# Wide units for 6 to 30, with one side bank for experts and output and one for the wide group

## The diff under test

All units from 6 to 30 are wide, those with an expert or a piece of output too. Experts and the output of side 0 use one side bank for everything, the wide group the other. A piece of an expert therefore waits for VectorE's read of the piece just before it; until now it mostly waited for that of two before. The first pass of a wide unit waits until the wide group of the unit before it has been copied out. The steps at which passes and operations stand in a unit stay as they were.

```diff
+        side_bank, wide_bank = x_bank
...
             def pe_expert(pe, e, pair_e, par, w):
...
-                bank = x_bank[w % 2]
                 if w == 0:
                     pe.wait_ge(fc_in[par], (pair_e + 1) * 64)
-                pe.wait_ge(x_read, e * EI + (X0 + w - 1 if w else X0))
+                pe.wait_ge(x_read, e * EI + (X0 + w))
...
-                    if w == 2:
-                        pe.wait_ge(x_read, e * EI + (X0 + 2))
-                    ins = nc.tensor.matmul(bank[:, 0:HC], e_w1[par][:, f * P:(f + 1) * P], e_xT[:, half * HC:(half + 1) * HC],
+                    ins = nc.tensor.matmul(side_bank[:, 0:HC], e_w1[par][:, f * P:(f + 1) * P], e_xT[:, half * HC:(half + 1) * HC],
                                            start=True, stop=True)
...
             def pe_pass(pe, u, i, final):
...
-                bank = x_bank[u % 2]
                 if (i, final) == (0, 0):
                     pe.wait_ge(wide_staged, 2 * (WIDE_BEFORE[u] + 1))
-                    pe.wait_ge(pv_copied, (u - 1) * GROUPS + 2)
-                    pe.wait_ge(x_read, X0 if u < EU else XO)
+                    pe.wait_ge(pv_copied, u * GROUPS + 2)
+                    pe.wait_ge(x_read, X0)
...
-            KINDS = ([FIRST, NORM, SIDE, ROUTE, QKV, QKV] + [WIDE] * (EU - 7) + [PLAIN] + [EXPERT] * E
-                     + [WIDE] * (UNITS - 3 - EU - E) + [PLAIN] + [FINAL] * 2)
+            KINDS = ([FIRST, NORM, SIDE, ROUTE, QKV, QKV] + [PLAIN] * (EU - 6) + [EXPERT] * E
+                     + [PLAIN] * (UNITS - 2 - EU - E) + [FINAL] * 2)
...
+            WIDES = [u < UNITS - 1 and k in (PLAIN, EXPERT, FINAL) for u, k in enumerate(KINDS)]
```

More of the change, by code:

```diff
@@ L959, in pe_expert @@
                     return
-                bank = x_bank[w % 2]
                 if w == 0:
                     pe.wait_ge(fc_in[par], (pair_e + 1) * 64)
-                pe.wait_ge(x_read, e * EI + (X0 + w - 1 if w else X0))
+                pe.wait_ge(x_read, e * EI + (X0 + w))
                 if w < 2:
                     for t in range(w * TB, min(CT, (w + 1) * TB)):
-                        ins = nc.tensor.transpose(bank[:, (t % TB) * P:(t % TB + 1) * P], e_x[par][:, t, :], ident[:, :])
+                        ins = nc.tensor.transpose(side_bank[:, (t % TB) * P:(t % TB + 1) * P], e_x[par][:, t, :], ident[:, :])
                 elif w < 2 + 2 * FCH:
                     f, half = (w - 2) // 2, (w - 2) % 2
-                    if w == 2:
-                        pe.wait_ge(x_read, e * EI + (X0 + 2))
-                    ins = nc.tensor.matmul(bank[:, 0:HC], e_w1[par][:, f * P:(f + 1) * P], e_xT[:, half * HC:(half + 1) * HC],
+                    ins = nc.tensor.matmul(side_bank[:, 0:HC], e_w1[par][:, f * P:(f + 1) * P], e_xT[:, half * HC:(half + 1) * HC],
                                            start=True, stop=True)
@@ L974, in pe_expert @@
                     t = w - 2 - 2 * FCH
-                    if t == 0:
-                        pe.wait_ge(x_read, e * EI + (X0 + 2 + 2 * FCH))
                     for f in range(FCH):
-                        ins = nc.tensor.matmul(bank[:, 0:D], e_h[:, f, t * P:(t + 1) * P], e_w2[par][:, f, :], start=f == 0, stop=f == FCH - 1)
+                        ins = nc.tensor.matmul(side_bank[:, 0:D], e_h[:, f, t * P:(t + 1) * P], e_w2[par][:, f, :], start=f == 0, stop=f == FCH - 1)
                 ins.then_inc(x_made, 1)
@@ L987, in dve_expert @@
                     t0, t1 = w * TB, min(CT, (w + 1) * TB)
-                    ins = nc.vector.tensor_copy(e_xT[:, t0 * P:t1 * P], bank[:, 0:(t1 - t0) * P])
+                    ins = nc.vector.tensor_copy(e_xT[:, t0 * P:t1 * P], side_bank[:, 0:(t1 - t0) * P])
                 elif w < 2 + 2 * FCH:
                     f, half = (w - 2) // 2, (w - 2) % 2
-                    ins = nc.vector.tensor_scalar(e_h[:, f, half * HC:(half + 1) * HC], bank[:, 0:HC],
+                    ins = nc.vector.tensor_scalar(e_h[:, f, half * HC:(half + 1) * HC], side_bank[:, 0:HC],
                                                   b1_s[:, :, :].rearrange("p e f -> p (e f)")[:, ds(e * FCH + f, 1)], 0.0, ALU.add, ALU.max)
@@ L996, in dve_expert @@
                         dve.wait_ge(fc_out, e * 16 + 16)
-                    ins = nc.vector.tensor_tensor(e_o[:, t, :], bank[:, 0:D], e_b2[par][:, :], ALU.add)
+                    ins = nc.vector.tensor_tensor(e_o[:, t, :], side_bank[:, 0:D], e_b2[par][:, :], ALU.add)
                 ins.then_inc(x_read, 1)
@@ L1038, in pe_output @@
                     for q in range(TB):
-                        ins = nc.tensor.transpose(x_bank[0][:, q * P:(q + 1) * P], hv[:, n * TB + q, :], ident[:, :])
+                        ins = nc.tensor.transpose(side_bank[:, q * P:(q + 1) * P], hv[:, n * TB + q, :], ident[:, :])
                     ins.then_inc(x_made, 1)
@@ L1044, in pe_output @@
                         k = slice(0, D if n < NQ_SIDE else OUT_ROWS)
-                        ins = nc.tensor.matmul(x_bank[1][:, q * D:(q + 1) * D], hT0[k, q * P:(q + 1) * P], wo_s[k, :], start=True, stop=True)
+                        ins = nc.tensor.matmul(side_bank[:, q * D:(q + 1) * D], hT0[k, q * P:(q + 1) * P], wo_s[k, :], start=True, stop=True)
                     ins.then_inc(x_made, 1)
@@ L1052, in dve_output @@
                     dve.wait_ge(base_ready, CHUNKS)
-                    nc.vector.tensor_copy(hT0, x_bank[0][:, :]).then_inc(x_read, 1)
+                    nc.vector.tensor_copy(hT0, side_bank[:, :]).then_inc(x_read, 1)
                 if w == 2:
@@ L1056, in dve_output @@
                     b = base[:, n * TB:(n + 1) * TB, :]
-                    nc.vector.tensor_tensor(b, b, x_bank[1][:, :].rearrange("p (t d) -> p t d", d=D), ALU.add).then_inc(x_read, 1)
+                    nc.vector.tensor_tensor(b, b, side_bank[:, :].rearrange("p (t d) -> p t d", d=D), ALU.add).then_inc(x_read, 1)
             ov = out.rearrange("b (t p) d -> p (b t) d", p=P)
@@ L1233, in pe_pass @@
                 for kt in range(tiles):
-                    ins = wide_product(pe, bank, w, half, kt, V, lambda j, blk: source[:, (j * tiles + kt) * SEQ:(j * tiles + kt + 1) * SEQ],
+                    ins = wide_product(pe, wide_bank, w, half, kt, V, lambda j, blk: source[:, (j * tiles + kt) * SEQ:(j * tiles + kt + 1) * SEQ],
                                        opens=(i, final, kt) == (0, 0, 0), closes=bool(last and kt == tiles - 1))
@@ L1243, in pe_rest @@
                     half, kt = divmod(c, QT)
-                    ins = wide_product(pe, x_bank[u % 2], w, half, kt, Vst[u % 2],
+                    ins = wide_product(pe, wide_bank, w, half, kt, Vst[u % 2],
                                        lambda j, blk: Pr[long_no(u, w) % RING][:, blk * SEQ:(blk + 1) * SEQ])
@@ L1259, in dve_wide @@
                         dve.wait_ge(sc_read, scores_read(u))
-                        if KINDS[u - 1] == WIDE:
+                        if WIDES[u - 1]:
                             dve.wait_ge(pass_done, passes)
@@ L1280, in dve_wide @@
                         dve.wait_ge(pass_done, passes + 2 * i)
-                    elif KINDS[u - 1] == WIDE:
+                    elif WIDES[u - 1]:
                         dve.wait_ge(whole_done, WHOLE_BEFORE[u])
@@ L1345, in dve_products @@
                 dve.wait_ge(turned, u * GROUPS + q + 1)
-                bank = x_bank[u % 2] if q == GROUPS - 1 and KINDS[u] == WIDE else pv_bank[q % 2]
+                bank = wide_bank if q == GROUPS - 1 and WIDES[u] else pv_bank[q % 2]
                 nc.vector.tensor_scalar(pv_s[q % 2][:, :], bank[:, :], row_scale[:, q:q + 1], None, ALU.mult).then_inc(pv_copied, 1)
@@ L1416, in act_step @@
                     act.wait_ge(pv_done, 2 + LONG[n - RING] + 1)
-                if w == W - 2 and KINDS[u] == WIDE:
+                if w == W - 2 and WIDES[u]:
                     to, blocks = (t[:, :].rearrange("p (j b k) -> p j b k", j=GR, k=SEQ)[:, :, PIECES[-1][2]:, :] for t in (Pr[n % RING], T[par]))
@@ L1484, in attention_and_experts @@
             EU = 2 * EPAIR
-            FIRST, NORM, SIDE, ROUTE, QKV, PLAIN, EXPERT, FINAL, WIDE = range(9)
-            KINDS = ([FIRST, NORM, SIDE, ROUTE, QKV, QKV] + [WIDE] * (EU - 7) + [PLAIN] + [EXPERT] * E
-                     + [WIDE] * (UNITS - 3 - EU - E) + [PLAIN] + [FINAL] * 2)
-            D_CHUNKS = [{FIRST: 0, NORM: 3, SIDE: 3, ROUTE: 3, QKV: 3, PLAIN: 4, EXPERT: 4, FINAL: 4, WIDE: 4}[k] for k in KINDS]
+            FIRST, NORM, SIDE, ROUTE, QKV, PLAIN, EXPERT, FINAL = range(8)
+            KINDS = ([FIRST, NORM, SIDE, ROUTE, QKV, QKV] + [PLAIN] * (EU - 6) + [EXPERT] * E
+                     + [PLAIN] * (UNITS - 2 - EU - E) + [FINAL] * 2)
+            D_CHUNKS = [{FIRST: 0, NORM: 3, SIDE: 3, ROUTE: 3, QKV: 3, PLAIN: 4, EXPERT: 4, FINAL: 4}[k] for k in KINDS]
+            WIDES = [u < UNITS - 1 and k in (PLAIN, EXPERT, FINAL) for u, k in enumerate(KINDS)]
             def before(counts):
@@ L1497, in attention_and_experts @@
```

(16 more changed lines are left out.)

## The computation

```python
x = L0_attn_x
xn = _layernorm(x, axis=-1)
x = x + _L0_attn_ref(xn, ...) + _L0_ffn_ref(xn, ...)

# attention: 16 heads of 8; 16 channels wl, each with its own factors and softmax
Qw = Q * m; Kw = K * m                              # m = cos(phase) of this channel, per head
scores = jnp.einsum('bhqd,bhkd->bhqk', Qw, Kw) * SCALE
scores = scores * jnp.cos(KERR * scores * scores)
attn = jax.nn.softmax(scores, axis=-1)
acc = acc + jnp.einsum('bhqk,bhkd->bhqd', attn, V) * iw

# experts: top-1 of 8, capacity 640 tokens, hidden 512
h = jax.nn.relu(jnp.einsum('ecd,edh->ech', dispatch, w1) + b1[:, None, :])
expert_out = jnp.einsum('ech,ehd->ecd', h, w2) + b2[:, None, :]
```

## Baseline

| | before |
|---|---|
| median of 3 runs | 1753.26 us (1751.32, 1753.26, 1753.58) |
| span of the profiled execution | 1750.7 us |
| ScalarE (ACT) busy | 1698.0 us, 97% |
| VectorE (DVE) busy | 1550.4 us, 89% |
| TensorE (PE) busy | 1522.2 us, 87% |
| share of the chain that ended last | ACT 75%, PE 17%, DVE 3% |

### Its profile

One profiled execution on the slowest core, in us unless ns is written; L12 is line 12 of the kernel. 1 busy time (PEld: TensorE's weight loads), 2 busy tenths in 40 slices (PEclk: granted clock), 3 DMA queues, 4 the chain that ended last, 5 costly groups with the idle time before them and its releaser, 6 DMA issues.

```text
span 1750.7 us, 47054 instructions
## 1 busy us (share of the span) xinstructions
PE 1522.2 (87%) x20688; PEld 967.7 (55%) x20688; DVE 1550.4 (89%) x2310; ACT 1698.0 (97%) x517; POOL 215.0 (12%) x246
## 2 busy tenths in 40 slices
PE   6888888888888899999999988888888888888888
PEld 3454554555555566666666655555555555555555
DVE  5569799999988999999999998899999888998797
ACT  4899999999999999999999999999999999999996
POOL 4406000122110000000000000244430000000000
PEclk8999999999999999999999999999999999999999
DMA  3300000110001111011110000000000000000010
GB/s 123 101 15 16 15 3 32 53 53 24 26 9 36 36 44 43 16 31 44 44 44 23 14 11 16 24 26 26 26 9 16 15 15 15 16 10 7 2 28 26
DMA packets 45826, 49.70 MB, mean 28 GB/s; under 512 B 7564, under 2 KB 38324, under 8 KB 45620
## 3 DMA queue, kind: packets, MB, share of 16 engines
q1 hardware_dynamic: 42176, 42.11, 7.8%
q0 software_dynamic: 2048, 4.20, 0.8%
q10 hardware_dynamic: 1396, 0.33, 0.1%
HBM read 30.50 MB, written 15.73 MB: 26 GB/s over the span
## 4 chain that ended last, share of the span: by engine, by line
ACT 75%; PE 17%; DVE 3%; issue 3%; DMA 1%; SPq 0%; POOL 0%; DVEq 0%
ACT Pr L1426 73%; PE bank L1204 10%; PE bank L978 2%; ACT Pr L1419 2%; PE bank_b L1381 1%; PE bank L1354 1%; PE bank L1135 0%; DVE negmax L1125 0%; DVE T L1141 0%; DMA base<-in_L_attn_x_dram 0%; PE bank L1119 0%; PE bank L586 0%; PE bank L502 0%; PE bank L621 0%; PE bank L561 0%
## 5 line engine op out<-in xcount | busy, mean ns | idle before, releaser
L1426 ACT ACTIVATE Pr<-T 128x4096 f32<-128x4096 f32 x463 | 1628.5, 3604 | 13.6 <-PE bank L1204 12.7
L1204 PE MATMUL bank<-Pr,Vst 128*32 128x256 f32 x14912 | 904.0, 382 | 187.6 <-ACT Pr L1426 103.3
L1204 PEld LDWEIGHTS bank<-Pr,Vst 128*32 128x32 f32 x14912 | 498.6, 110 | 474.7 <-issue 272.8
L1125 DVE TENSOR_REDUCE negmax<-bank 128x2 f32<-128x512 f32 x248 | 159.1, 683 | 56.9 <-PE bank L1119 56.5
L1141 DVE COPY T<-bank 128x512 f32<-128x512 f32 x248 | 168.9, 684 | 21.1 <-PE bank L1135 19.1
L1381 PE MATMUL bank_b<-terms,ident 128*128 128x128 f32 x992 | 143.9, 278 | 1.1 <-DVE terms L1366 1.1
L1347 DVE TENSOR_SCALAR pv_s<-bank,row_scale 128x512 f32<-128x512 f32 x192 | 142.2, 741 | 0.9 <-PE bank L1204 0.8
L1381 PEld LDWEIGHTS bank_b<-terms,ident 128*128 128x128 f32 x992 | 126.0, 191 | 12.3 <-issue 8.6
L1354 PE MATMUL bank<-ident,pv_s 128*128 128x128 f32 x768 | 117.3, 275 | 3.4 <-DVE pv_s L1347 3.3
L1362 DVE RECIPROCAL rsum<-bank 128x48 f32<-128x48 f32 (+1 forms) x192 | 79.9, 416 | 36.0 <-PE bank L1354 35.7
L1366 DVE TENSOR_TENSOR terms<-bank,rsum 128x384 f32<-128x384 f32 (+1 forms) x192 | 98.5, 513 | 6.6
(11 more groups left out here) (249 smaller groups left out, 1388.3 us busy)
## 6 DMA issues: line engine op xcount, KB each, us to landing
Ks<-qk_parts SPq DMA_DIRECT2D x30, 288.0 KB
Qs<-qk_parts SPq DMA_DIRECT2D x90, 96.0 KB
qk_parts<-work SPq DMA_DIRECT2D x12, 384.0 KB, 3.0
work<-in_L_ffn_w_dram SPq DMA_DIRECT2D x16, 256.0 KB, 3.8
dispatched<-d_both SPq DMA_DIRECT2D x5, 512.0 KB, 6.3
region<-dispatched SPq DMA_DIRECT2D x8, 320.0 KB, 3.8
expert_out<-work SPq DMA_DIRECT2D x8, 320.0 KB, 2.9
out_dram<-base SPq DMA_DIRECT2D x8, 256.0 KB, 3.0
```

Of the source, the lines that this page charges most:

```text
L1125: nc.vector.reduce_max(negmax[par][:, ds(p * QT, QT)], sc_bank[rr][:, :].rearrange("p (t k) -> p t k", k=SEQ), AX.X, negate=True).then_inc ...
L1204: ins = nc.tensor.matmul(bank[VC * j:VC * (j + 1), half * SEQ:(half + 1) * SEQ], Vst[par][:, at:at + VC], moving, start=opens and half == ...
L1426: nc.scalar.activation(Pr[n % RING][:, :], T[par][:, :], ACT.Exp, scale=scales[u % 2][w]).then_inc(exp_done, 1)
```

## Forecast, written ahead of the run

ScalarE sets the pace in units 6 to 30, but TensorE would exceed it in the expert units. Eight experts at 2.5 us (+20) and three other units (−3) make +17 us: 1770 us, between 1758 and 1785.

## On the chip

Change in run time: +0.75%.

The changed kernel takes 1766.92 us (median of 4 runs, 1764.54 to 1767.96) against 1753.42 us: a ratio of 1.0075, 95% interval 1.0063 to 1.0086. It is slower by 13.5 us.

A forecast was written before the change was run, and what follows sets the result against it.

The forecast's parts named there:

- The other three wide units (9, 29 and 30): Non-expert units made wide, said to have room for TensorE's extra work: 3 × 1.0 = −3 us in all.
- TensorE's added work: In each wide unit, quarters made by six operations are multiplied twice: TensorE held 44.14 us against 40.44, 3.70 us more.
- The 0.7 us of issue ahead of the attention products: In expert units, part of TensorE's 1.9 us idle before its attention products; said to stay while 1.1 us mostly go.
- TensorE pays for it: In expert units, second products push TensorE over ScalarE's 51.77 us pace, to about 55.4 us, 2.5 us more than now.
- VectorE would nearly fit: In expert units, VectorE, at about 52.7 us, would nearly fit; a wide unit gives it 1.62 us more.
- The single side bank: In expert units, a step waits for VectorE's read of the step before; unsized extra, left in the range's upper half.

## Afterwards

### Why the prediction came out near, and where its reasons failed

- Direction and size. 1770 us was forecast and 1766.92 measured; an expert unit was put at 55.4 us and takes 55.26. The other three wide units (9, 29 and 30) were put at −3 us; they give about −2.5 in the trace, and the kernel with wide units everywhere except at the experts takes 1750.55 us, 0.9983 of before. The forecast added up to +17 us and the measured difference is 13.5; in the profiled pair the units of the change add up to more, and 2.5 us that arise ahead of unit 6 go the other way.
- TensorE's added work, forecast as 3.70 us a unit, is 2.43 us (busy 53.46 against 51.03). The term was read as the difference of a wide and a plain unit's windows, and the plain unit's window was cut wrongly: a plain unit's last channel is multiplied in step 0 of the next unit, so its window lacked 32 recorded matmuls of its own and held 8 of the wide unit before. The missing 24, at 1.86 us for 32, are 1.4 us.
- The 0.7 us of issue ahead of the attention products, which was to stay, went: in the changed kernel TensorE has no idle time there (0.0 us).
- The step "TensorE pays for it" failed as the cause by itself. With half of the products of the four larger passes left out, TensorE did 1.35 us less in an expert unit, and the unit fell by 0.42 us only; with VectorE's reads of the experts' pieces also put ahead of its operations, the same cut saved nothing.
- The step "VectorE would nearly fit" failed. It looked at VectorE's total, forecast at 52.7 us a unit; that total hardly rose (51.16 against 51.09), and VectorE is nonetheless what TensorE waits for. One operation of a six-operation piece covers two quarters and takes 2.28 us, where one quarter's took 1.22, and the pieces stand in the steps in which units without an expert have them. VectorE's gapless stretch from its read of the expert's piece in step 4 to that in step 12 grew from 27.53 to 31.58 us, while ScalarE needs 28.1 us for eight steps. The idle time of VectorE went to the other end of the unit, where it waits for TensorE.
- The single side bank was named as an extra in the upper half of the range. By itself it costs no time: with plain experts on the single bank the unit is 52.95 us, as before. With wide experts it is one of the places where the wait lands: letting the pieces alternate between two banks took the unit from 55.26 to 54.68 us, and TensorE then waited for VectorE at the experts' second layer.

The main cause of the 13.5 us is the six-operation method in the eight expert units, about 2.3 us each: undone there and kept everywhere else, the kernel takes 1750.55 us. There it adds 2.43 us to TensorE and crowds 4.05 us more of VectorE's work into steps 5 to 12, in units in which both engines had under 2 us of idle time. The chain that ended last agrees: in an expert unit of the changed kernel it lies on TensorE for some 48 us, on VectorE for about 7 and on ScalarE not at all; with half of the larger passes' products left out, VectorE's part is 15.7 us. Supporting this: in four of the edited kernels, with more or less work for TensorE and with one bank or two, the crowded stretch stayed at 31.57 to 31.59 us, and none of these units fell under 54.2 us. Putting VectorE's reads ahead of its operations returned 1.07 us a unit, moving VectorE's operations alone 0.25 us, cutting TensorE's passes alone 0.42 us; the moved operations and the cut together returned 1.50 us. So each limit stands right behind the other.

That the estimate came out so near is luck: a term that was too large (3.70 for 2.43 us of TensorE's work) stood in for one that was left out of the middle of the range (1.8 us of waits for VectorE's reads). What stays open is how the 2.32 us divide between the two engines: no kernel was run with VectorE's six operations and none of TensorE's added work, and none with the added work and VectorE's seven operations.

By the Trainium skill, Perfetto Trace Analysis, section Identifying the Most-Contended Engine, the share of time in which VectorE is busy is a fair measure of how close it is to its limit. Before the change the trace agrees: VectorE was busy for 51.09 of the 52.90 us of an expert unit. For the change itself its busy time is no guide, and the measurement decides: it stayed at 51.1 us while the gapless stretch grew by 4.05 us and VectorE held TensorE up.

### What to carry to other kernels

An engine's busy time says whether the work fits into a unit, not whether it fits into the steps where it stands: measure the longest stretch without a gap against the pace of the engine that leads, step by step. When two ordered engines are both nearly full, a cut on one exposes the other, so test the cuts together as well as one at a time. And before two windows are subtracted, see which work at their edges belongs to the neighbour.

### What the runs showed of the hardware

Four products that go to different groups of 32 columns of TensorE run side by side: two recorded matmuls of one group took 0.41 us, the eight of all four groups 0.43 us. Leaving out three of the four groups in two half passes saved 0.1 us of TensorE's busy time in a unit (52.01 against 52.11), leaving out half of the tiles of four passes 1.35 us.
